# Attention queries formed for two pairs of images at once

## The diff under test

`x_s` and `q_t` hold two pairs. The strided pixels of two pairs are loaded by one transfer into a single buffer. The queries of pairs 0 and 1 are formed by themselves as before; from then on every odd body forms those of the next two pairs by four products of 196 columns, two into bank 0 and two into bank 1, with a wait for the scores of each bank and an increment after each half. ScalarE copies each half by itself. Even bodies form no queries. `g_product` reads its pair's columns of `q_t`. ScalarE's loop is unrolled by two bodies.

```diff
@@ -158,9 +158,9 @@
 
 
         x_t = [sb(f"x_t{p}", [CA, 2 * N]) for p in range(2)]
-        x_s = [sb(f"x_s{p}", [CA, T2]) for p in range(2)]
+        x_s = sb("x_s", [CA, 2 * T2])
         x_b = [sb(f"x_b{p}", [128, 2, KS, CA]) for p in range(2)]
-        q_t = sb("q_t", [QR, HCH, T2])
+        q_t = sb("q_t", [QR, HCH, 2 * T2])
         g_t = sb("g_t", [CA, 2, ROWS])
         probs = sb("probs", [CR, 2, CH, NPAD])
         neg_max = sb("neg_max", [CR, 2, CH])
...
@@ -284,7 +284,8 @@
                     sp.dma_start(idx_b[:, k, :], idx_flat[k * WK:(k + 1) * WK].partition_broadcast(HALF)).then_inc(idx_in[k], 16)
 
                 def load_xt(i, p):
-                    sp.dma_start(x_s[p][0:C, :], d["x_s"][:, ds(i * T2, T2)]).then_inc(xt_in[p], 16)
+                    if p == 0:
+                        sp.dma_start(x_s[0:C, :], d["x_s"][:, ds(i * T2, 2 * T2)]).then_inc(xt_in[p], 16)
                     sp.dma_start(x_t[p][0:C, :], d["x_t"][:, ds(i * 2 * N, 2 * N)]).then_inc(xt_in[p], 16)
 
                 def load_xn(i, p):
...
@@ -315,6 +316,8 @@
                     for p in range(2):
                         i = 2 * j + p
                         sp.wait_ge(s_ready, 6 * i - 6)
+                        if p == 0:
+                            sp.wait_ge(q2_ready, i)
                         load_xt(i, p)
                         sp.wait_ge(px_ready, 2 * i - 2)
                         load_xn(i, p)
...
@@ -474,7 +478,12 @@
                 def copy_q(i, o=q_bank):
 
                     act.wait_ge(q2_ready, i + 1)
-                    nc.scalar.copy(q_t[:], o[0:QR, 0:HCH * T2].rearrange("p (c t) -> p c t", c=HCH)).then_inc(q2_copied, 1)
+                    nc.scalar.copy(q_t[:, :, i * T2:(i + 1) * T2], o[0:QR, 0:HCH * T2].rearrange("p (c t) -> p c t", c=HCH)).then_inc(q2_copied, 1)
+
+                def copy_q_both(i, half):
+
+                    act.wait_ge(q2_ready, i + half + 1)
+                    nc.scalar.copy(q_t[:, 2 * half:2 * half + 2, :], bank[half][0:QR, 0:4 * T2].rearrange("p (c t) -> p c t", c=2)).then_inc(q2_copied, 1)
 
                 def copy_g_mid(i, o=s_bank[1]):
 
...
@@ -505,8 +514,11 @@
                     exps(2 * j + 1, 1, range(1, 2))
                     if not first:
                         copy_px(2 * j - 1, 1)
-                    if not last:
-                        copy_q(j + 1)
+                    if first:
+                        copy_q(1)
+                    if odd and not last:
+                        copy_q_both(j + 1, 0)
+                        copy_q_both(j + 1, 1)
                     exps(2 * j + 1, 1, range(2, 4))
                     if not last:
                         copy_g_mid(j + 1)
...
@@ -528,11 +540,13 @@
                 for a in range(2):
                     nc.scalar.copy(proj[:, 3 * a:3 * a + 3, :], m_bank[a][:, 0:384].rearrange("p (c e) -> p c e", c=3)).then_inc(weights_copied, 1)
                 exps(0, 0)
-                body(0, first=True)
-                body(1, second=True)
-                with act.Fori(2, NP - 1) as j:
-                    body(j)
-                body(NP - 1, last=True)
+                body(0, False, first=True)
+                body(1, True, second=True)
+                with act.Fori(1, NP // 2 - 1) as j:
+                    body(2 * j, False)
+                    body(2 * j + 1, True)
+                body(NP - 2, False)
+                body(NP - 1, True, last=True)
                 for b in range(2):
                     copy_px(2 * NP - 2 + b, b)
                     relu(2 * NP - 2 + b)
...
@@ -1114,27 +1128,36 @@
                 def loaded(i, p, n=1):
                     return 16 * n * (i // 2 + 1) if isinstance(i, int) else 8 * n * (i - p) + 16 * n
 
-                def q_product(i, p, first=False):
-
-                    pe.wait_ge(xt_in[p], loaded(i, p, 2))
-                    if first:
+                def q_product(i):
+
+                    if i == 0:
+                        pe.wait_ge(xt_in[0], 32)
                         pe.wait_ge(weights_copied, 1)
                     else:
                         pe.wait_ge(ttr_done, CH * (2 * i - 1) + 2)
-                    o = bank[4] if first else q_bank
+                    o = bank[4] if i == 0 else q_bank
                     for c in range(HCH):
-                        ins = nc.tensor.matmul(o[0:QR, c * T2:(c + 1) * T2], wq_t[:, c, :], x_s[p][:], start=True, stop=True)
+                        ins = nc.tensor.matmul(o[0:QR, c * T2:(c + 1) * T2], wq_t[:, c, :], x_s[:, i * T2:(i + 1) * T2], start=True, stop=True)
                     ins.then_inc(q2_ready, 1)
 
-                def g_product(i, first=False):
-
-                    pe.wait_ge(q2_copied, i + 1)
+                def q_product_both(i):
+
+                    pe.wait_ge(xt_in[0], loaded(i, 0, 2))
+                    for half in range(2):
+                        pe.wait_ge(ttr_done, CH * (2 * i - 1) + 2 * half + 2)
+                        for c in range(2):
+                            ins = nc.tensor.matmul(bank[half][0:QR, 2 * c * T2:2 * (c + 1) * T2], wq_t[:, 2 * half + c, :], x_s[:], start=True, stop=True)
+                        ins.then_inc(q2_ready, 1)
+
+                def g_product(i, p, first=False):
+
+                    pe.wait_ge(q2_copied, i + 1 if p == 1 or first else i + 2)
                     if not first:
                         pe.wait_ge(ttr_done, 2 * CH * i)
                     o = m_bank if first else s_bank
                     for c in range(HCH):
                         for j in range(HR):
-                            ins = nc.tensor.matmul(o[j][0:CA, c * T2:(c + 1) * T2], k_aug[j * KD:(j + 1) * KD, c, :], q_t[j * KD:(j + 1) * KD, c, :],
+                            ins = nc.tensor.matmul(o[j][0:CA, c * T2:(c + 1) * T2], k_aug[j * KD:(j + 1) * KD, c, :], q_t[j * KD:(j + 1) * KD, c, p * T2:(p + 1) * T2],
                                                    start=True, stop=True)
                     ins.then_inc(g_ready, 1)
 
...
@@ -1142,6 +1165,8 @@
 
                     for c in chunks:
                         m = chunk_rows(c)
+                        if b == 0 and c == 0 and p == 1:
+                            pe.wait_ge(xt_in[1], loaded(i, 1))
                         if b == 0 and c in (0, 3):
                             pe.wait_ge(g_copied, 2 * i + c // 3 + 1)
                         if b == 0 and c == 1:
...
@@ -1194,14 +1219,16 @@
                             pe.wait_ge(h_copied, j - 1)
                         o_product(2 * j - 2, 0)
                         px_product(2 * j - 1, 1, 1 - p, j - 1)
-                    if not last:
-                        q_product(j + 1, 1 - p)
+                    if first:
+                        q_product(1)
+                    if p == 1 and not last:
+                        q_product_both(j + 1)
                     s_product(2 * j + 1, 1, p, chunks=range(4, CH))
                     if not first:
                         pe.wait_ge(a_ready, 2 * j - 1)
                         o_product(2 * j - 1, 1)
                     if not last:
-                        g_product(j + 1)
+                        g_product(j + 1, 1 - p)
 
                 pe.wait_ge(parts_step, 5)
                 bias_product(0)
```

More of the change, by code:

```diff
@@ L352, in _ @@
                     nc.gpsimd.memset(x_t[p][C:CA, :], 1.0).then_inc(ones_set, 1)
-                    pool.wait_ge(ones_set, 2 * p + 1)
-                    nc.gpsimd.memset(x_s[p][C:CA, :], 1.0).then_inc(ones_set, 1)
-                pool.wait_ge(ones_set, 4)
+                    if p == 0:
+                        pool.wait_ge(ones_set, 1)
+                        nc.gpsimd.memset(x_s[C:CA, :], 1.0).then_inc(ones_set, 1)
+                pool.wait_ge(ones_set, 3)
                 nc.gpsimd.memset(ones[:], 1.0).then_inc(ones_made, 1)
@@ L496, in relu, with body @@
                     nc.scalar.activation(o_u[:], o_bank[:, 0:6 * NQ], ACT.Relu, bias=three[:, 0:1]).then_inc(u_ready, 1)
-                def body(j, first=False, second=False, last=False):
+                def body(j, odd, first=False, second=False, last=False):
                     if not first:
@@ L1215, in _ @@
                 bias_product(3)
-                pe.wait_ge(ones_set, 4)
-                q_product(0, 0, first=True)
+                pe.wait_ge(ones_set, 3)
+                q_product(0)
                 bias_product(4)
@@ L1225, in _ @@
                 ins.then_inc(weights_turned, 1)
-                g_product(0, first=True)
+                g_product(0, 0, first=True)
                 bias_product(5)
```

## What the kernel has to compute

```python
B, RES, RES_, STRIDE = (64, 14, 7, 2)
N, N_ = (RES * RES, RES_ * RES_)            # 196 pixels, 49 queries
H, KD, AR = (12, 32, 2)
kv = linear_bn(x, kv_w, ...).reshape(Bsz, N, H, KD + D)
k, v = (kv[..., :KD], kv[..., KD:])
xs = x.reshape(Bsz, RES, RES, IN_DIM)[:, ::STRIDE, ::STRIDE].reshape(Bsz, N_, IN_DIM)
q = linear_bn(xs, q_w, ...).reshape(Bsz, N_, H, KD)
attn = jnp.einsum('bqhd,bkhd->bhqk', q, k) * scale + bias
attn = jax.nn.softmax(attn, axis=-1)
out = jnp.einsum('bhqk,bkhd->bqhd', attn, v).reshape(Bsz, N_, DH)
out = jax.nn.hard_swish(out)
return linear_bn(out, proj_w, ...)
```

## The kernel as it stood

| | before |
|---|---|
| time, median of 3 | 769.32 us |
| profiled execution | 763.05 us, span 761.2 us |
| PE busy | 664.1 us, 87% |
| DVE, ACT, POOL busy | 446.1, 372.9, 264.1 us |
| `q_product`, line 1126 | 256 records |
| `copy_px`, line 488 | 64 copies, 692 ns each |

### Its profile

How to read it: one execution, slowest core, us unless ns; L and a number is a source line. 1 busy time by engine, 2 the same in 40 slices (tenths; PEclk the granted TensorE clock), 3 DMA queues, 4 the chain that set the end, 5 groups by cost and what they waited for, 6 DMA issues and landing times.

```text
span 761.2 us, 28357 instructions
## 1 busy us (share of the span) xinstructions
PE 664.1 (87%) x10694; PEld 580.7 (76%) x10694; DVE 446.1 (59%) x1875; ACT 372.9 (49%) x1104; POOL 264.1 (35%) x455
## 2 busy tenths in 40 slices
PE   5999999999999999999999668999869995876771
PEld 5889999999999999999999546666656775865760
DVE  6567676767666676767666625656567786211110
ACT  1176666666666666666666245555324330322220
POOL 3033333323233333333233100422330212688874
PEclk9999999999999999999999798888859997889797
DMA  8823323131323323131322000000007100455531
GB/s 216 169 74 76 85 56 93 47 93 46 93 64 75 79 61 93 47 93 46 93 60 72 1 3 3 3 3 3 3 0 213 48 22 9 110 125 125 125 61 16
DMA packets 38479, 51.38 MB, mean 67 GB/s; under 512 B 12799, under 2 KB 28590, under 8 KB 38428
## 3 DMA queue, kind: packets, MB, share of 16 engines
q1 hardware_dynamic: 33308, 47.24, 24.6%
q0 software_dynamic: 5120, 3.42, 3.4%
HBM read 45.61 MB, written 5.02 MB: 67 GB/s over the span
## 4 chain that ended last, share of the span: by engine, by line
PE 65%; DVE 11%; POOL 8%; issue 6%; DMA 5%; ACT 3%; SPq 1%; POOLq 0%; DVEq 0%
PE psum L1166 17%; PE psum L1151 15%; PE psum L1181 7%; PE psum L1173 5%; POOL out_dram L442 4%; PE psum L1137 4%; PE psum L1126 3%; POOL tok L434 3%; DMA out_dram<-y,idx_all 3%; PE psum L1391 2%; DMA idx_b<-in_idx_dram 2%; PE psum L1333 2%; PE psum L1357 1%; PE psum L1280 1%; ACT ln L544 1%
## 5 line engine op out<-in xcount | busy, mean ns | idle before, releaser
L381 POOL TENSOR_SCALAR probs<-probs,p_rec 128x196 f32<-128x196 f32 (+1 forms) x320 | 132.9, 428 | 270.9 <-DVE p_rec L775 270.9
L470 ACT ACTIVATE probs<-probs,neg_max 128x196 f32<-128x196 f32 (+1 forms) x320 | 143.4, 449 | 56.5 <-DVE neg_max L748 56.4
L748 DVE CUSTOM_DVE_ANT_0 probs<-psum,bias_neg 128x196 f32<-128x196 f32 (+1 forms) x320 | 103.4, 353 | 107.9 <-PE psum L1151 94.5
L1166 PE MATMUL psum<-p_t,x_b 32*97 32x160 f32 (+1 forms) x3584 | 141.0, 297 | 0.0
L1151 PE MATMUL psum<-x_t,g_t 97*128 97x196 f32 (+1 forms) x640 | 128.0, 341 | 0.0
L1166 PEld LDWEIGHTS psum<-p_t,x_b 32*97 32x97 f32 x3584 | 124.1, 161 | 2.0
L1151 PEld LDWEIGHTS psum<-x_t,g_t 97*128 97x128 f32 (+1 forms) x640 | 101.7, 185 | 7.3 <-issue 6.3
L761 DVE STREAM_TRANSPOSE p_t<-probs 128x448 f32<-128x448 f32 (+1 forms) x192 | 102.9, 547 | 1.7 <-POOL probs L381 1.5
L488 ACT COPY px_t<-psum 97x640 f32<-97x640 f32 x64 | 44.3, 692 | 56.9 <-PE psum L1166 56.9
L1181 PEld LDWEIGHTS psum<-px_t,v_aug 97*64 97x64 f32 x1536 | 50.6, 139 | 24.5 <-issue 16.5
L1181 PE MATMUL psum<-px_t,v_aug 97*64 97x49 f32 x1536 | 58.6, 226 | 8.4 <-DVE a_t L784 7.1
(11 more groups left out here) (208 smaller groups left out, 994.8 us busy)
## 6 DMA issues: line engine op xcount, KB each, us to landing
x_b<-in_x_b_dram SPq DMA_DIRECT2D x128, 169.8 KB, 3.3
w<-in_w_dram SPq DMA_DIRECT2D x32, 256.0 KB
x_t<-in_x_t_dram SPq DMA_DIRECT2D x32, 147.0 KB, 2.8
idx_b<-in_idx_dram SPq DMA_DIRECT2D x7, 525.2 KB
prob_rows<-rows SPq DMA_DIRECT2D x1, 1764.0 KB
out_dram<-out_g SPq DMA_DIRECT2D x8, 196.0 KB
x_s<-in_x_s_dram SPq DMA_DIRECT2D x32, 36.8 KB, 3.0
b<-in_b_dram SPq DMA_DIRECT2D x16, 49.0 KB
```

Of the source, the lines that this page charges most:

```text
L381: ins = nc.gpsimd.tensor_scalar(probs[0:m, kp, c, 0:N], probs[0:m, kp, c, 0:N], p_rec[0:m, kp, c:c + 1], 0.0, ALU.mult, ALU.add)
L470: nc.scalar.activation(probs[0:m, kp, c, 0:N], probs[0:m, kp, c, 0:N], ACT.Exp, bias=neg_max[0:m, kp, c:c + 1], scale=-1.0, accum_out=p_su ...
L748: ins = nc.vector.tensor_tensor_reduce(out=probs[0:m, kp, c, 0:N], in0=s_bank[c // 2][0:m, (c % 2) * N:(c % 2 + 1) * N], in1=bias_neg[0:m, ...
L1166: ins = nc.tensor.matmul(px_bank[r][0:CA, 0:n * SQ], x_b[p][SQ * r:SQ * (r + 1), b, j, :], p_t[b][SQ * r:SQ * (r + 1), 0:n, j * SQ:(j + 1) ...
```

## Measured

The kernel now needs 0.79% more time.

The changed kernel takes 776.13 us (median of 20 runs, 767.6 to 780.76), the kernel before 768.87 us in the same comparison (20 runs, 761.01 to 773.61). The ratio is 1.0079, with a 95% interval of 1.0052 to 1.0105: slower by 0.8%, clear of the noise.

The account below looks back on a forecast made before the run. TensorE was taken to bound the attention loop. Odd bodies grow 0.57 us, even ones gain about 0.2 us, net +0.37 us for two pairs, 15 times: +5.5 us, forecast as 774.5 us, range 768 to 780.

Parts of the forecast that it names:

- its own time and newly bared waits: Attention loop: TensorE, busy 40.00 of 40.00 us, sets the time, along with any wait the new order lays bare.
- the even body gains about 0.2 us: Even body: loses 0.76 us of query products but then waits for ScalarE's px copy, so gains only about 0.2 us.
- 263.8: Even body: trace time in us until roughly which TensorE would stand waiting for the px copy, ending at 263.64.
- the odd body grows by 1.33 - 0.76 = 0.57 us: Odd body: forming queries for two pairs takes 1.33 us in place of 0.76, so it grows by 0.57 us.
- the 1.33 us: Odd body: claimed TensorE time of eight query records of 196 columns, 0.167 us each as in the score products.
- on work alone two pairs would gain 0.19 us: Two bodies: counting TensorE work without waits, merging would gain 0.19 us, with some issue time.
- together 0.37 us for two pairs: Two bodies: odd growth of 0.57 less even gain of 0.2 gives +0.37 us, 15 times, +5.5 us.
- the second bank's wait, the split copy of q and the doubled pixel load are hidden: Loop: scores were read long before, g follows the output product, the load has most of a body; no cost.
- The way to the other side: Even body: copy wait hides little, 0.76 us and 0.2 us of issue return; two pairs gain 0.39 us, 763.5 us.

## Afterwards

### Why the prediction was right

A body of the loop handles one pair of images. The main cause of the 0.8%: TensorE is busy all the time in the attention loop, and the query products of a body also covered ScalarE's 0.69 us copy, out of the px banks (the result of `px_product`), that the following output product needs. With the products of two pairs moved into every second, odd body, the even bodies, now without them, wait for that copy: of the 0.76 us taken out, 0.56 us are not gained, 0.42 us of them recorded as TensorE idle until the copy ends, and the body gets only 0.20 us shorter (12.20 to 12.00 us). The odd bodies, with the products of both pairs, get 0.65 us longer (12.31 to 12.97 us). That is 0.45 us for two pairs, 6.8 us over 15 of them.

Point by point:

- The prediction: TensorE never rests in the loop, so its own time and newly bared waits are what counts. Right. After the change it is idle for 6.4 us out of 360, 15 times 0.42 us, and each of these ends with the copy.
- The prediction: the even body gains about 0.2 us, since one score chunk can't cover the copy. Right, 0.20 us. The prediction let the output product begin at 263.8, 0.16 us behind the end of the copy, and gave no source for that step; measured it is 0.14 us. Putting two query products back into these bodies, 0.42 us whose result nothing uses, cost nothing (12.00 us); putting all four back, 0.76 us, cost 0.20 us (12.20 us), the sum of their work being then the longer one. Sharing the copy between two engines, which cut it to 0.49 us, made the body 11.76 us.
- The prediction: the odd body grows by 1.33 - 0.76 = 0.57 us. The mechanism was right and the size was off: the eight records of 196 columns take 1.41 us, and the body grew by 0.65 us. The mis-sized term is the 1.33 us. It is eight times the steady distance of 0.167 us and leaves out that the first record of such a group takes 0.08 us more, while the 0.76 us that it is set against was measured over a whole group and holds those 0.08 us. The steady distance itself was right: records two to eight are 0.166 us apart. One wait in place of the two between the halves left the group at 1.41 us, so the added wait is not the reason.
- The prediction: on work alone two pairs would gain 0.19 us. It is 0.11 us, by the same 0.08 us: two groups of 0.76 us against one of 1.41 us.
- The prediction: together 0.37 us for two pairs, 5.5 us in all, 774.5 us. Measured 0.45 us for two pairs, 6.8 us over 15, and 7.3 us between the medians (776.13 and 768.87 us), with an interval of 4 to 8 us. The term above makes up 15 times 0.08 = 1.2 us of what was missing; the last 0.5 us lie within the interval. The forecast's own sum is a little off as well: 769.32 + 5.5 is 774.8.
- The prediction: the second bank's wait, the split copy of q and the doubled pixel load are hidden. Right. With one wait for both banks the bodies stayed as they were. The second copy of q ends at 282.36 and the products that need it begin at 282.94. With the products put back to one pair in each body and the buffers, the transfer and ScalarE's unrolled loop left as changed, the bodies were those of before (12.20 and 12.31 us), so the doubled load costs nothing in the loop.
- The way to the other side, that the even body would give back all of its 0.76 us and 0.2 us of issue, did not happen: 0.20 us of issue still lie ahead of the score chunk's weight load, and the copy holds the output product.

What the width itself is worth was shown by forming both pairs in the odd body with products of 98 columns: 13.00 us, against 12.97 with 196. So of the change's 0.45 us, the place costs 0.49 and the width gives back about 0.04. The wide products take 1.41 us for what sixteen records of 98 columns do in 1.44 us. Two separate groups of eight take 1.52 us; of the 0.11 us saved against them, 0.08 comes from one group in place of two, since the first record's extra is paid once, and 0.03 from the width.

The Trainium skill, in "Perfetto Trace Analysis", section "Matmuls", says: "Larger matmuls are more efficient than smaller matmuls, when possible." At 98 and 196 columns of float32 this case's traces show 2% (1.41 against 1.44 us). The Trainium skill, in "TensorE: Matmul & The Clock Gate", section "Wait — 56ns, not 53.3ns?", puts the fixed cost of one bf16 matmul at the fast clock at about 2.5 ns above its columns; taken over to the records here, as an estimate, eight fewer of them save 0.02 us, and the traces, at a granted clock of 1.00, show 0.03.

### What to carry to other kernels

Work on the bounding engine that seems only to cost time may also cover another engine's latency. Before it is moved or merged, measure from the trace how long the cover has to be (here the copy and its two hand-overs, 0.98 us from the end of `px_product` to the start of the output product) and what work is left to cover it (here a score chunk of 0.42 us): only the difference between the old cover and that length, 1.18 - 0.98 = 0.20 us, is gained, while the place that takes the work in pays in full. Spreading such work evenly over the iterations can be worth more than fewer, larger instructions. A product that nobody reads, put into the suspected gap in two sizes, shows how large the gap is.

When the cost of a new group of products is worked out from an old one, both have to be taken the same way: whole groups against whole groups, or steady distances against steady distances. Here the mixture of the two hid 0.08 us in each of 15 bodies.

### What the runs showed of the hardware

- Twice the columns cost nearly twice the time: within a group, 0.085 us a record at 98 columns of float32 and 0.166 us at 196, with weights of 97 by 96 loaded for each. The fixed cost that wider products could save was 0.004 us a pair of records.
- The first record of a group behind `px_product` takes more: 0.16 and 0.25 us at the same two widths, 0.08 us above the others. For the score chunk, with 76 weight columns, it is 0.06 us (268.27 to 268.50 in an even body, 0.23 us against 0.166). The extra is the smaller one with fewer weight columns; whether it is the group's first weight load that nothing covers was not tested.
- From the end of ScalarE's copy of 97 by 640 elements to the start of the output product that waits for it lie 0.14 us (the issue time of the chain, from 269.12 on), and from the start of TensorE's next work to the start of the copy 0.15 us. These hand-overs are part of the length that has to be covered.
- A copy by ScalarE out of PSUM, where TensorE's results lie, takes 0.69 us for 640 elements a row and 0.43 us for 320, so halving it saves 0.26 us and not 0.35. The Trainium skill, in "ScalarE: Activation LUTs", section "What ACT_TABLE_LOAD costs", gives 186 ns plus 0.833 ns an element for an activation with immediate operands; that estimate is 0.72 and 0.45 us, and the trace agrees within 5%.
- Bodies repeated within 0.02 us before the change and within 0.06 us in every run of this case, apart from the first and the last ones, while whole times of the same kernel scattered by 13 us. The stretch behind the last projection took 318.0 and 318.8 us at a granted clock of 0.84 and 324.5 us at 0.82, with the same 3314 TensorE records. A difference of half a per cent is seen in the period of the loop long before it is seen in the time.
